# Attention and experts in one kernel: uses of PSUM ordered by places in time, experts' steps in several units, marks ahead only between neighbouring slots, last values in two halves

## The chip, the cores and the metric

The kernel runs on one core of a Trainium2 chip. The metric is the device time of one execution in microseconds (us). The core's engines are PE (matrix multiply, TensorE), DVE (VectorE), ACT (ScalarE), POOL (GpSimd) and SP, which here only issues DMAs. Each engine runs its own instructions in order, and semaphores connect them. PE writes to PSUM, DVE and ACT read it; POOL works on SBUF.

## The reference

The input x has 4 batches of 1024 tokens of 128 numbers; all is float32. It is normalized (xn), then goes through an attention with 16 heads of 64 and through 16 experts, and the two are multiplied:

```
scores = einsum('nbsd,nbSd->nbsS', K, Q) / sqrt(64);  scores = triu(scores)
scores = where(scores == 0, finfo(float32).min, scores)
attn   = softmax(scores, axis=-1)
v_down = einsum('nbss,nbsd->nbsd', attn, xn @ WV_down)     # the diagonal of attn alone
s      = xn + mean over heads of v_down @ WV_up
expert = (silu(xn @ gate.T) * (xn @ up.T)) @ down.T        # the two best experts of a token, weighted
out    = x + s * silu(expert)
```

Of the softmax only its diagonal is used, but its sum takes all scores of a row on and right of the diagonal. A score that is exactly 0 counts as masked, which is why each block of scores is compared with 0 before its largest element is sought.

## The kernel before

**Units and items.** A unit is a batch and a pair of heads (h0, h1); there are 32, eight to a batch. A unit has 12 items. Items 0 to 7 are one block of 128 rows of one head each, h0 and h1 in turn, 1024, 896, 768 and 640 columns wide (two items a width); items 8 to 11 hold a block of both heads side by side, 2 x 512, 2 x 384, 2 x 256 and 2 x 128. For an item PE multiplies K by Q (line 660, a head takes 64 of PE's 128 rows) and adds a masking triangle (lines 665, 666). DVE makes a mark of the zeros (`zero_mark`, line 871), adds it and takes each row's extreme in one pass (`masked`, `all_nmax`, line 881; "masking" from here on), and ACT takes the exponential with its row sum (line 606). Some items (`COPIED`) are first copied by ACT to SBUF as bf16 (line 590), and the mark is made from the copy.

**Slots.** PSUM is cut into four slots of 1024 columns. Everything that PE writes there is a use, and the uses take the slots in rotation, in the order of one list, `ORDER`: each use waits until the use four places before it has been read (`slot_free`). PE, DVE, ACT and, after the change, SP and POOL too walk through this one list. ACT makes the copies of a use and then the exponentials of the use three places back (`LEAD`).

**The other uses.** Q and K of the next unit (line 655, copied by ACT, line 538); N, L, R in units 0 to 2 (transposes, logits and ranks of the routing); V, T, D for the values of one tile of 128 tokens: V multiplies xn by WV_down (line 729), DVE scales it with the diagonal of the softmax (line 922), T transposes (735), ACT copies (555), D multiplies by WV_up (740) and DVE adds (927). X, G, G, H, Y are one group of eight expert tiles, ten groups in all: X transposes the gathered tokens (749), DVE copies (933); two G multiply by the gate and up weights (760), ACT takes a tanh (562), DVE makes the gate and the product (892, 898); H transposes (766), ACT copies (567); Y multiplies by the down weights (771) and ACT copies (572). S is the step from sums to probabilities: SP stores a unit's exponentials and reads the diagonal back, DVE inverts the sums, POOL does the rest (lines 431 to 440). F is one of eight final groups: POOL gathers the experts' results with eight indirect DMAs (line 450, `fetch`) and weighs them (458, 462, `weigh`), ACT takes a tanh (580), DVE multiplies (942, 946), POOL adds x (467), SP sends the result out.

**What sets the order.** `order()` puts each use behind an item of its unit, by hand: in units 9 to 18 `0 1 T 2 3 Q X 4 5 D 6 7 G G 8 9 K V H 10 11 Y`, in units 19 to 31 the same without X, G, H and Y. DVE makes the mark of item k + 1 ahead of the masking of item k, except where k + 1 is item 1, 10 or 0 (`LATE`). POOL's order of probabilities and final groups is written out as calls, and SP works unit by unit. Batch 3's values all come after the last unit.

Of the kernel before, what the change touches and what calls it, by code (L numbers as in the profile page):

```python
# [12 lines left out]
P = 128  # L13
# [18 lines left out]
MOE_UNIT = 9  # L32
RING = 2
# [7 lines left out]
LEAD = 3  # L41
FINAL = 4
# [13 lines left out]
COPIED = [3, 5, 7, 9]  # L56

LATE = [1, 10, 0]
# [5 lines left out]

def order():

    out = []
    for u in range(UNITS):  # L70
        b, hp = u // PAIRS, u % PAIRS
        turns = u - PAIRS - 1
        tile = u - PAIRS
        m = u - MOE_UNIT
        moe = 0 <= m < GROUPS
        here = [[] for _ in range(ITEMS)]
# [10 lines left out]
        if b and hp == 0:  # L87
            here[4].append(("S", b - 1))
        for g in range(FINALS):
            if u == final_unit(g):  # L90
                here[6].append(("F", g))
        if u == 0:
            here[1].append(("N", 1))
            here[2].append(("L", 0))
            here[4].append(("N", 2))
            here[5].append(("L", 1))
            here[7].append(("N", 3))
            here[8].append(("L", 2))
            here[10].append(("L", 3))
        if u == 1:  # L100
            here[1].append(("route", 0))
            here[8].append(("route", 1))
        if u == 2:
            here[1].append(("route", 2))
            here[6].append(("R", 0))
        for n in range(ITEMS):
            out.append(("item", ITEMS * u + n))
            if n == 3 and u + 1 < UNITS:
                out.append(("Q", u + 1))
            if n == 9 and u + 1 < UNITS:  # L110
                out.append(("K", u + 1))
            out += here[n]
    last = TILES - PAIRS
    out += [("T", last - 1), ("D", last - 1), ("F", 5), ("S", BATCH - 1)]
    for t in range(last, TILES):
        out.append(("V", t))
        if t > last:
            out.append(("T", t - 1))
        if t > last + 1:
            out.append(("D", t - 2))  # L120
        if t == last + 6:
            out.append(("F", 6))
    out += [("T", TILES - 1), ("D", TILES - 2), ("D", TILES - 1), ("F", 7)]
    return out


def final_unit(g):

    first = MOE_UNIT + GROUPS + 1
    return max(first + g, FINAL * (g + 1) + PAIRS) if g < 5 else None  # L130
# [3 lines left out]
ORDER = order()  # L134
TAKEN = [use for use in ORDER if use[0] in SLOTTED]


def slot_of(use):
    return TAKEN.index(use) % SLOTS


def program(nc, x, wq, wk, wvd, wvu, gate_w, gate_up_w, down_w, out, routed, expert_out, exps_dram):
    ctx = ExitStack()
    with ctx:  # L144
# [111 lines left out]
        def _(sp):  # L256
# [46 lines left out]
            for u in range(UNITS):  # L303
                m = u - MOE_UNIT
                if -1 <= m < GROUPS - 1:
                    load(m + 1)
                if 0 <= m < GROUPS:
                    store(m)
                for g in range(FINALS):
                    if final_unit(g) == u:  # L310
                        give_out(g)
                diagonals(u, u % SETS)
            for g in range(5, FINALS):
                give_out(g)
# [4 lines left out]
        def _(pool):  # L319
# [151 lines left out]
            for g in range(2):  # L471
                fetch(g)
                weigh(g)
# [512 lines left out]
```

## Time and profile before

| | us |
|---|---|
| median of three runs (1181.07 to 1189.49) | 1181.31 |
| the profiled execution | 1185.26 |
| its span, first to last instruction | 1183.3 |
| PE busy | 962.9 (81%) |
| DVE busy | 751.4 (63%) |
| ACT busy | 656.1 (55%) |
| POOL busy | 201.0 (17%) |

The profiled execution is 0.3% above the median. PE's busy time counts modelled ends of pipelined matmuls, so a busy PE is not PE at its peak; two matmuls of the two heads may run at once and are counted once. The granted clock is PE's share of 2.4 GHz, between 0.5 (1.2 GHz) and 1.0; its mean over the span is 0.857. Busy shares over the whole span mix the opening, units with and without experts, and the tail, so the rows are read by stretch.

### The profile page before, as it was taken

The page shows a single profiled execution, that of the slowest core. Times are in us where ns is not written, and L with a number is a line of the kernel's source. Part 1 is how long each engine was busy: PE and PEld are TensorE (multiplying, and loading weights), DVE is VectorE, ACT ScalarE, POOL GpSimd, SP SyncE. Part 2 cuts the span into 40 slices and gives each one's busy share as a digit, 9 for nine tenths or more (in the row PEclk, how much of TensorE's full clock was granted, in tenths as well). Part 3 has the DMA queues.
Part 4 walks back from the last instruction along what each step waited for, and adds up shares of the span by engine and source line. Part 5 has one row for each costly group of instructions (what it writes and reads, how often), then busy time and mean ns, then how long its engine had stood idle before and what let it go on. Part 6 is the DMA issues. An engine that isn't in the chain of part 4 may idle for free. (4 is left out here: it accounts for less than half of the span.)

```text
span 1183.3 us, 13404 instructions
## 1 busy us (share of the span) xinstructions
PE 962.9 (81%) x4289; PEld 566.1 (48%) x4290; DVE 751.4 (63%) x1607; ACT 656.1 (55%) x1319; POOL 201.0 (17%) x241
## 2 busy tenths in 40 slices
PE   4896889988887888788878887988886688888976
PEld 2553444444554545455545545544443244444555
DVE  7468788887455545555455455477775577788733
ACT  3455677776445444544454454476674576767622
POOL 1000687710000000000000000514002630060020
PEclk9677788888788868987787888699999799999789
DMA  9211022331022021021120210312111221121110
GB/s 330 79 37 36 37 66 88 101 87 55 0 72 71 1 72 54 18 72 54 19 72 1 72 54 1 84 41 63 45 46 50 69 53 37 37 81 37 37 45 18
DMA packets 117093, 67.71 MB, mean 57 GB/s; under 512 B 69408, under 2 KB 110368, under 8 KB 112672
## 3 DMA queue, kind: packets, MB, share of 16 engines
q1 hardware_dynamic: 112928, 58.47, 17.0%
q0 software_dynamic: 4096, 8.40, 2.5%
q8 instruction: 34, 0.56, 0.2%
q14 instruction: 35, 0.29, 0.1%
HBM read 16.52 MB, written 50.33 MB: 57 GB/s over the span
## 5 line engine op out<-in xcount | busy, mean ns | idle before, releaser
L660 PE MATMUL ps<-qT,kT 64*128 64x512 f32 (+3 forms) x1536 | 527.7, 594 | 84.5 <-DVE all_nmax L881 83.2
L606 ACT ACTIVATE ex<-masked,all_nmax 128x512 f32<-128x512 f32 (+7 forms) x512 | 392.6, 768 | 133.1 <-DVE all_nmax L881 125.6
L871 DVE TENSOR_SCALAR zero_mark<-ps 128x1024 bf16<-128x1024 f32 (+5 forms) x256 | 241.8, 954 | 289.6 <-PE ps L666 287.9
L881 DVE CUSTOM_DVE_ANT_0 masked<-ps,zero_mark 128x512 f32<-128x512 f32 (+7 forms) x512 | 370.0, 750 | 6.2 <-DVE zero_mark L871 3.3
L660 PEld LDWEIGHTS ps<-qT,kT 64*128 64x128 f32 x1536 | 225.0, 212 | 277.4 <-issue 154.9
L590 ACT ACTIVATE copied_sc<-ps 128x768 bf16<-128x768 f32 (+2 forms) x128 | 103.0, 805 | 131.4 <-PE ps L666 131.4
L871 DVE TENSOR_SCALAR zero_mark<-copied_sc 128x768 bf16<-128x768 bf16 (+2 forms) x128 | 50.7, 396 | 89.0 <-ACT copied_sc L590 88.4
L606 ACT ACTIVATION_READ_ACCUMULATOR ex<-masked,all_nmax 128x1 f32 x512 | 96.3, 188 | 0.0
L666 PE MATMUL ps<-swapped_tri,swapped_ident 64*128 64x128 bf16 x512 | 96.3, 233 | 0.0
L665 PE MATMUL ps<-tri_bf,ident_bf 64*128 64x128 bf16 x512 | 96.2, 233 | 0.0
L655 PE MATMUL ps<-xnT,wq_sb 128*128 128x512 f32 x128 | 72.3, 693 | 28.1 <-DVE all_nmax L881 27.1
L740 PE MATMUL ps<-wvu_sb,vT 128*128 128x128 f32 x512 | 81.7, 326 | 14.2 <-DVE all_nmax L881 13.0
L655 PE MATMUL ps<-xnT,wk_sb 128*128 128x512 f32 x128 | 71.3, 684 | 22.5 <-DVE all_nmax L881 20.3
L740 PEld LDWEIGHTS ps<-wvu_sb,vT 128*128 128x128 f32 x512 | 76.0, 236 | 18.5 <-DVE all_nmax L881 15.1
L450 POOL DMA_INDIRECT shared<-expert_out_dram,row_of x64 | 61.1, 954 | 135.1 <-DMA expert_out_dram<-shared 117.0
L555 ACT ACTIVATE vT<-ps 128x1024 f32<-128x1024 f32 x32 | 32.8, 1024 | 84.7 <-PE ps L735 84.7
L431 POOL TENSOR_TENSOR all_diag<-all_diag,all_esum 128x128 f32<-128x128 f32 x4 | 1.8, 455 | 434.5 <-DVE all_esum L914 431.9
L666 PEld LDWEIGHTS ps<-swapped_tri,swapped_ident 64*128 64x128 bf16 x512 | 44.6, 103 | 56.9 <-issue 44.7
L729 PE MATMUL ps<-wvd_sb,xnT 128*128 128x512 f32 x128 | 62.7, 615 | 4.9 <-DVE all_nmax L881 4.9
L421 POOL DMA_INDIRECT routed_dram<-xn,row_of x64 | 62.1, 971 | 19.4 <-issue 19.4
L665 PEld LDWEIGHTS ps<-tri_bf,ident_bf 64*128 64x128 bf16 x512 | 45.1, 105 | 40.7 <-issue 29.6
L655 PEld LDWEIGHTS ps<-xnT,wq_sb 128*128 128x128 f32 x128 | 24.1, 210 | 52.1 <-DVE all_nmax L881 32.5
(120 smaller groups left out, 690.2 us busy)
## 6 DMA issues: line engine op xcount, KB each, us to landing
exps_dram<-ex SPq DMA_DIRECT2D x32, 1024.0 KB, 3.9
routed_dram<-zero_row SPq DMA_DIRECT2D x1, 5120.0 KB, 26.3
xg<-routed_dram SPq DMA_DIRECT2D x10, 512.0 KB, 3.9
expert_out_dram<-shared SPq DMA_DIRECT2D x10, 512.0 KB, 3.2
x_sb<-x_dram SPq DMA_DIRECT2D x4, 512.0 KB, 5.3
out_dram<-x_sb SPq DMA_DIRECT2D x8, 256.0 KB, 2.3
gate_up_sb<-gate_up_dram SPq DMA_DIRECT2D x1, 1536.0 KB, 8.2
down_sb<-down_dram SPq DMA_DIRECT2D x1, 1024.0 KB, 8.9
```

The lines of the kernel that those rows point to most:

```text
L421: nc.gpsimd.indirect_dma_start(routed, bass.IndirectOffsetOnAxis(ap=row_of[:, k, t:t + 1], axis=0), xn[:, t, :], None).then_inc(sent[r], 16)
L450: nc.gpsimd.indirect_dma_start(yg[:, r, j, k, :], None, expert_out, bass.IndirectOffsetOnAxis(ap=row_of[:, k, FINAL * g + j:FINAL * g + j ...
L590: nc.scalar.activation(cut(copied_sc[:, c % RING, :], n, w), cut(place(use), n, w), ACT.Copy).then_inc(scores_copied, 1)
L606: ins = nc.scalar.activation(ex[:, s, h * SEQ + P * i:(h + 1) * SEQ], masked[:, n % MASKED, off:off + width(i)], ACT.Exp, bias=all_nmax[:, ...
L655: ins = nc.tensor.matmul(ps[:, at + half * BANK:at + (half + 1) * BANK], w, xnT[:, cols:cols + BANK], start=True, stop=True)
L660: nc.tensor.matmul(ps[:, at + lo:at + hi], kT[d, s, P * i:P * (i + 1)], qT[d, s, P * i + lo:P * i + hi], start=True, stop=lo > 0)
L665: nc.tensor.matmul(ps[:, at:at + P], ident_bf[d, :], tri_bf[d, :], start=False, stop=False)
L666: return nc.tensor.matmul(ps[:, at:at + P], swapped_ident[d, :], swapped_tri[d, :], start=False, stop=True)
L729: ins = nc.tensor.matmul(ps[:, at + half * BANK:at + (half + 1) * BANK], xnT[:, P * idx:P * (idx + 1)], wvd_sb[:, half * BANK:(half + 1) * ...
L740: ins = nc.tensor.matmul(ps[:, at:at + EMB], vT[:, idx % RING, k * P:(k + 1) * P], wvu_sb[:, k, :], start=(k == 0), stop=(k == PAIRS - 1))
L871: nc.vector.tensor_scalar(cut(zero_mark[:, n % 4, :], n, w), src, 0.0, NEG, ALU.is_equal, ALU.mult).then_inc(marked, 1)
L881: ins = nc.vector.tensor_tensor_reduce(out=masked[:, n % MASKED, off:off + width(i)], in0=place(("item", k), off, width(i)), in1=zero_mark ...
```

## The change

**A list sorted by time.** `order()` now gives each use a place in time, counted in units: item n of unit u stands at u + (n + 0.5)/12, the others at numbers of the tables `AT`, `MOE_AT`, `MOE_PACE` and so on, and the list is sorted by them. A group of experts has its X at 9.324 + 1.034 m and its other steps 0.498, 0.640, 1.146 and 1.386 units later, so that its five uses lie in two or three units and two groups overlap. An expert unit now reads `0 1 Q 2 T 3 X 4 D 5 H 6 7 8 Y K 9 G 10 V 11 G` (unit 10) to `0 G 1 Q 2 G T 3 4 D 5 6 7 X 8 H K 9 10 V 11 Y` (unit 18), a unit without experts `0 1 Q 2 T 3 4 D 5 6 7 8 K 9 10 V 11`. The experts reach to the end of unit 19.

**Marks.** DVE makes the mark of the next item ahead only if that item takes the very next slot; otherwise it makes it just ahead of its own masking. Each G is finished by itself (gate and product), no longer both after the second.

**Copies.** `COPIED` is now items 1, 4, 7, 8 and 11.

**Values of batch 3 in two halves.** Its probabilities come in two steps, after four pairs of heads (unit 28) and after eight, and its V, T, D are 16 half jobs of four pairs. Five of the first eight lie in units 28 to 31.

**Final groups.** F0 to F4 move from units 20, 21, 22, 24 and 28 to units 26 to 30; POOL follows the list and gathers one group ahead. SP follows the list too: a unit's exponentials are stored at item 2 of the next unit, and a result goes out at the next F.

**Inside an item** PE does the first 512 columns, the triangles, then the other columns; for items of both heads it does both heads' scores and then the triangles in turn.

The diff, cut to its core:

```diff
-MOE_UNIT = 9
+SAVE_AT = 2
+LOAD_UNIT = 8
-COPIED = [3, 5, 7, 9]
-
-LATE = [1, 10, 0]
+COPIED = [1, 4, 7, 8, 11]
+SPLIT = [(0, 0, 8), (1, 0, 8), (2, 0, 8), (3, 0, 4), (3, 4, 4)]
 def order():
-        if tile >= 0:
-            here[9].append(("V", tile))
-        if turns >= 0:
-            here[1].append(("T", turns))
-            here[5].append(("D", turns))
-        if moe:
-            here[3].append(("X", m))
-            here[7] += [("G", 2 * m), ("G", 2 * m + 1)]
-            here[9].append(("H", m))
-            here[11].append(("Y", m))
...
+    timed = [((k + 0.5) / ITEMS, ("item", k)) for k in range(ITEMS * UNITS)]
+    for u in range(1, UNITS):
+        timed += [(u - 1 + AT["Q"], ("Q", u)), (u - 1 + AT["K"], ("K", u))]
...
+    for i, (b, first, count) in enumerate(SPLIT):
+        start = PAIRS * b + first + count
+        pace = TAIL_PACE if start >= UNITS else 1.0 if count == PAIRS else HALF_PACE * SPLIT[i + 1][2] / 4
+        for t in range(ROWS):
+            at = start + AT["V"] + pace * t if start < UNITS else UNITS + 0.15 + pace * t
+            jobs.append((at, (ROWS * b + t, first, count)))
...
+    for m in range(GROUPS):
+        at = MOE_AT + MOE_PACE * m
+        timed += [(at, ("X", m)), (at + AT["G"], ("G", 2 * m)), (at + AT["G2"], ("G", 2 * m + 1)), (at + AT["H"], ("H", m)), (at + AT["Y"], ("Y", m))]
+    timed.sort()
...
+AT = dict(Q=0.184, K=0.766, N=[0.010, 0.701, 0.931], L=[0.436, 0.693, 0.711, 1.011],
+          route=[1.757, 1.957, 2.157], R=2.696, S=0.132, V=0.949, T=0.301, D=0.457,
+          G=0.498, G2=0.640, H=1.146, Y=1.386)
+MOE_AT, MOE_PACE = 9.324, 1.034
+HALF_PACE, TAIL_PACE, TAIL_T, TAIL_D = 0.612, 0.257, 0.272, 0.654
+FINAL_AT, FINAL_PACE = 26.460, 1.000
+FETCH_FROM, FETCH_PACE = 322, 12
...
         @block.sync
+            for kind, idx in ORDER:
+                if kind == "X" and idx + 1 < GROUPS:
+                    load(idx + 1)
+                elif kind == "Y":
+                    store(idx)
+                elif kind == "F" and idx:
+                    give_out(idx - 1)
+                elif kind == "item" and idx % ITEMS == SAVE_AT and idx >= ITEMS:
+                    diagonals(idx // ITEMS - 1, (idx // ITEMS - 1) % SETS)
...
         @block.gpsimd
+            for kind, idx in ORDER:
+                if kind == "S":
+                    probabilities(idx)
+                elif kind == "item" and idx >= FETCH_FROM and (idx - FETCH_FROM) % FETCH_PACE == 0 and ahead < FINALS:
+                    fetch(ahead)
+                    if ahead:
+                        weigh(ahead - 1)
+                    ahead += 1
...
         @block.tensor
+                if n < 2 * BIG:
+                    (h, i, _), = ITEM[n]
+                    scores(h, s, i, at, 0, BANK)
+                    triangle(h, 0, at)
+                    triangle(h, 1, at)
+                    scores(h, s, i, at, BANK, width(i)).then_inc(scores_ready, 1)
...
         @block.vector
                 if kind == "item":
-                    late = (idx + 1) % ITEMS in LATE
-                    if not late:
+                    if idx and PLACE[kind, idx] > PLACE[kind, idx - 1] + 1:
+                        mark(idx)
+                    if PLACE.get((kind, idx + 1)) == PLACE[kind, idx] + 1:
                         mark(idx + 1)
                     mask_max(idx)
-                    if late and idx + 1 < ITEMS * UNITS:
-                        mark(idx + 1)
                 elif kind == "G":
                     gate(idx)
-                    if idx % 2:
-                        hidden(idx - 1)
-                        hidden(idx)
+                    hidden(idx)
```

**How instructions move.** Line numbers of the changed kernel differ from those before.

DVE in an expert unit before, from the mark of item 4 to the mark of item 7 (L871 mark, L881 masking with its extreme, L933 copy of X, L927 end of D):

```order
L871 TENSOR_SCALAR zero_mark<-ps 128x768
L881 ISA masked,all_nmax<-ps,zero_mark 128x896
L881 ISA all_nmax 128x1
L933 COPY shared<-ps 128x1024
L871 TENSOR_SCALAR zero_mark<-copied_sc 128x768
L881 ISA masked,all_nmax<-ps,zero_mark 128x768
L881 ISA all_nmax 128x1
L871 TENSOR_SCALAR zero_mark<-ps 128x640
L881 ISA masked,all_nmax<-ps,zero_mark 128x768
L881 ISA all_nmax 128x1
L927 SCALAR_TENSOR_TENSOR xn<-ps,xn 128x128
L871 TENSOR_SCALAR zero_mark<-copied_sc 128x640
```

The mark of item 4 (768 columns) stands ahead of the masking of item 3 (896 columns), though PE does Q and X between the two items. DVE in an expert unit now (unit 10), from item 2 to the mark of item 5 (L889 mark, L899 masking, L958 copy of X, L952 end of D):

```order
L889 TENSOR_SCALAR zero_mark<-ps 128x896
L899 ISA masked,all_nmax<-ps,zero_mark 128x896
L899 ISA all_nmax 128x1
L889 TENSOR_SCALAR zero_mark<-ps 128x896
L899 ISA masked,all_nmax<-ps,zero_mark 128x896
L899 ISA all_nmax 128x1
L958 COPY shared<-ps 128x1024
L889 TENSOR_SCALAR zero_mark<-copied_sc 128x768
L899 ISA masked,all_nmax<-ps,zero_mark 128x768
L899 ISA all_nmax 128x1
L952 SCALAR_TENSOR_TENSOR xn<-ps,xn 128x128
L889 TENSOR_SCALAR zero_mark<-ps 128x768
```

Each masking there stands right behind its own mark, and X and D lie between items 3 and 4 and between 4 and 5.

PE in an expert unit before, from T to the start of item 4 (L735 T, L660 scores, L665 and L666 triangles, L655 Q, L749 X):

```order
L735 MATMUL ps<-ident,pair_buf 128x128 x8
L660 MATMUL ps<-qT,kT 128x512
L660 MATMUL ps<-qT,kT 128x384
L665 MATMUL ps<-tri_bf,ident_bf 128x128
L666 MATMUL ps<-swapped_tri,swapped_ident 128x128
L660 MATMUL ps<-qT,kT 128x512
L660 MATMUL ps<-qT,kT 128x384
L665 MATMUL ps<-tri_bf,ident_bf 128x128
L666 MATMUL ps<-swapped_tri,swapped_ident 128x128
L655 MATMUL ps<-xnT,wq_sb 128x512 x2
L749 MATMUL ps<-ident,xg 128x128 x8
L660 MATMUL ps<-qT,kT 128x512
```

Items 2 and 3, one of each head, are neighbours. PE now (unit 10), from T to the start of item 5 (L752 T, L665 scores, L672 triangles, L767 X, L758 D):

```order
L752 MATMUL ps<-ident,pair_buf 128x128 x8
L665 MATMUL ps<-qT,kT 128x512
L672 MATMUL ps<-tri_bf,ident_bf 128x128
L672 MATMUL ps<-swapped_tri,swapped_ident 128x128
L665 MATMUL ps<-qT,kT 128x384
L767 MATMUL ps<-ident,xg 128x128 x8
L665 MATMUL ps<-qT,kT 128x512
L672 MATMUL ps<-tri_bf,ident_bf 128x128
L672 MATMUL ps<-swapped_tri,swapped_ident 128x128
L665 MATMUL ps<-qT,kT 128x256
L758 MATMUL ps<-wvu_sb,vT 128x128 x8
L665 MATMUL ps<-qT,kT 128x512
```

Items 3 and 4 stand alone between T, X and D, and the triangles follow the first 512 columns.

POOL before, from the third batch's probabilities (unit 24) to the fourth final group (L431 to L440 probabilities, L450 gather, L458 and L462 weighing, L467 adding x):

```order
L431 TENSOR_TENSOR all_diag<-all_diag,all_esum 128x128
L432 TENSOR_SCALAR all_nmax<-all_nmax 128x128
L434 TENSOR_SCALAR all_esum<-all_diag 128x128
L436 TENSOR_TENSOR all_nmax<-all_nmax,all_esum 128x128
L440 TENSOR_TENSOR prob<-all_diag,all_nmax 128x16x8
L450 DMA shared<-expert_out_dram,row_of 128x128 x8
L458 TENSOR_TENSOR shared<-shared,top_w 128x1024
L462 TENSOR_TENSOR xg<-shared 128x512
L467 TENSOR_TENSOR x_sb<-x_sb,xg 128x512
```

Gather and weighing of the fourth group follow these probabilities directly. POOL now, from the end of the same probabilities (L449) to the end of the second group (L459 gather, L467 and L471 weighing, L476 adding x):

```order
L449 TENSOR_TENSOR prob<-all_diag,all_nmax 128x16x8
L459 DMA shared<-expert_out_dram,row_of 128x128 x16
L467 TENSOR_TENSOR shared<-shared,top_w 128x1024
L471 TENSOR_TENSOR xg<-shared 128x512
L476 TENSOR_TENSOR x_sb<-x_sb,xg 128x512
L459 DMA shared<-expert_out_dram,row_of 128x128 x8
L467 TENSOR_TENSOR shared<-shared,top_w 128x1024
L471 TENSOR_TENSOR xg<-shared 128x512
L476 TENSOR_TENSOR x_sb<-x_sb,xg 128x512
```

After them POOL gathers the first two groups in a row; a group's weighing comes behind the next one's gather.

## Rows read from the trace of the kernel before

**Rows 1.** Busy time by stretch: each engine, us busy (instructions), granted clock of PE.

```profile
core 0: us, PE busy (x) PEld busy (x) DVE busy (x) ACT busy (x) POOL busy (x), PEclk, DMA share, GB/s
...
33.10:142.60 109.50, 92.63 (x355) 52.06 (x356) 72.66 (x156) 59.07 (x124) 14.15 (x28) 0.71 0.11 31
142.60:282.10 139.50, 124.83 (x533) 65.64 (x533) 118.99 (x266) 106.63 (x229) 79.65 (x89) 0.85 0.27 80
282.10:750.10 468.00, 381.97 (x1637) 243.35 (x1634) 241.13 (x512) 220.57 (x433) 5.40 (x9) 0.81 0.16 47
750.10:893.80 143.70, 122.44 (x588) 64.92 (x587) 108.06 (x236) 96.91 (x199) 33.04 (x30) 0.97 0.17 46
893.80:940.90 47.10, 26.50 (x119) 13.85 (x116) 22.73 (x50) 19.38 (x42) 21.93 (x25) 0.78 0.19 50
940.90:1129.70 188.80, 162.58 (x796) 89.88 (x793) 144.67 (x321) 132.08 (x275) 33.75 (x31) 0.96 0.18 50
1129.70:1183.30 53.60, 38.35 (x233) 29.34 (x231) 17.06 (x24) 9.34 (x12) 9.14 (x10) 0.88 0.12 35
```

**Rows 2.** Busy time by stretch, Exp instructions of line 606 alone.

```profile
282.10:750.10 468.00, 133.72 (x323) 0.81 0.16 47
```

**Rows 3.** Waits, units 9 to 18: engine and line, total us, times, longest.

```profile
DVE zero_mark L871 <- PE ps L666: 197.5, 57, 6.8
```

**Rows 4.** Busy time by stretch, one unit of attention and values.

```profile
967.40:994.00 26.60, 23.34 (x120) 12.61 (x116) 20.70 (x47) 19.15 (x42) 0.00 (x0) 1.00 0.14 40
```

**Rows 5.** Costliest groups of instructions: busy us, mean ns, idle before and releasers.

```profile
L760 PE MATMUL ps<-gate_up_sb,shared 128*128 x160 | 36.1, 390 | 14.9 <-DVE all_nmax L881 14.2 <-issue 0.7
...
L771 PE MATMUL ps<-down_sb,shared 96*128 x160 | 32.9, 390 | 15.9 <-DVE pair_buf L922 15.9
...
L749 PE MATMUL ps<-ident,xg 128*128 128x128 f32 x80 | 10.4, 273 | 0.0
...
L933 DVE COPY shared<-ps 128x1024 f32<-128x1024 f32 x10 | 12.2, 1220 | 0.0
L898 DVE TENSOR_TENSOR hid<-ps,hid 128x384 f32<-128x384 f32 x20 | 10.2, 549 | 0.0
```

**Rows 6.** Instructions in order of time, the unit of rows 4.

```profile
969.84 1.98 PE L655 MATMUL ps<-xnT,wq_sb 128*128 128x512 f32 x4 [1.36 <-DVE all_nmax L881]
...
973.46 0.96 DVE L871 TENSOR_SCALAR zero_mark<-ps 128x768 bf16<-128x768 f32 x1 [2.36 <-PE ps L666]
...
980.70 1.14 PE L660 MATMUL ps<-qT,kT 64*128 64x512 f32 x4 [0.82 <-DVE all_nmax L881]
```

**Rows 7.** Groups of instructions by shape: marks of DVE, copies of ScalarE.

```profile
L871 DVE TENSOR_SCALAR zero_mark<-ps 128x1024 bf16<-128x1024 f32 x96 | 117.2, 1221 | 112.9 <-PE ps L666 111.9
...
L871 DVE TENSOR_SCALAR zero_mark<-copied_sc 128x896 bf16<-128x896 bf16 x32 | 15.4, 481 | 6.9 <-ACT copied_sc L590 6.9
...
L590 ACT ACTIVATE copied_sc<-ps 128x768 bf16<-128x768 f32 x64 | 51.7, 808 | 48.0 <-PE ps L666 48.0
```

**Rows 8.** Instructions in order of time, unit 24.

```profile
908.65 1.03 POOL L450 DMA_INDIRECT shared<-expert_out_dram,row_of  x1
...
923.42 0.63 ACT L580 ACTIVATE final_buf<-xg 128x512 f32<-128x512 f32 x1 [17.34 <-POOL xg L462]
```

**Rows 9.** Instructions in order of time, the tail.

```profile
1138.80 0.46 POOL L440 TENSOR_TENSOR prob<-all_diag,all_nmax 128x128 f32<-128x128 f32 x1
...
1145.94 1.95 PE L740 MATMUL ps<-wvu_sb,vT 128*128 128x128 f32 x16
...
1150.32 1.95 PE L740 MATMUL ps<-wvu_sb,vT 128*128 128x128 f32 x16
...
1174.27 0.29 DVE L927 SCALAR_TENSOR_TENSOR xn<-ps,xn 128x128 f32<-128x128 f32 x1 [1.49 <-PE ps L740]
```

**Rows 10.** DMA issues of the page: KB each, median us to landing.

```profile
exps_dram<-ex SPq DMA_DIRECT2D x32, 1024.0 KB, 3.9
```

More of the change, by code:

```diff
@@ L53, with segment @@
 ITEM = items()
-COPIED = [3, 5, 7, 9]
-LATE = [1, 10, 0]
+COPIED = [1, 4, 7, 8, 11]
 def width(i):
     return SEQ - P * i
+SPLIT = [(0, 0, 8), (1, 0, 8), (2, 0, 8), (3, 0, 4), (3, 4, 4)]
+def segment(job):
+    t, first, count = JOBS[job]
+    return SPLIT.index((t // ROWS, first, count))
 def order():
[L69 to L76, printed above, removed]
-        if tile >= 0:
-            here[9].append(("V", tile))
-        if turns >= 0:
-            here[1].append(("T", turns))
-            here[5].append(("D", turns))
-        if moe:
-            here[3].append(("X", m))
-            here[7] += [("G", 2 * m), ("G", 2 * m + 1)]
-            here[9].append(("H", m))
-            here[11].append(("Y", m))
[L87 to L124, printed above, removed]
@@ L127, in final_unit @@
-def final_unit(g):
-    first = MOE_UNIT + GROUPS + 1
-    return max(first + g, FINAL * (g + 1) + PAIRS) if g < 5 else None
+    timed = [((k + 0.5) / ITEMS, ("item", k)) for k in range(ITEMS * UNITS)]
+    for u in range(1, UNITS):
+        timed += [(u - 1 + AT["Q"], ("Q", u)), (u - 1 + AT["K"], ("K", u))]
+    for c in range(1, 4):
+        timed.append((AT["N"][c - 1], ("N", c)))
+    for c in range(4):
+        timed.append((AT["L"][c], ("L", c)))
+    for part in range(3):
+        timed.append((AT["route"][part], ("route", part)))
@@ new lines, in order @@
+    assert place_of["N", 3] < place_of["L", 3] < place_of["route", 0] and place_of["route", 2] < place_of["R", 0] < place_of["X", 0]
+    for m in range(GROUPS):
+        assert place_of["X", m] < place_of["G", 2 * m] < place_of["G", 2 * m + 1] < place_of["H", m]
+        assert m == 0 or place_of["Y", m - 1] < place_of["G", 2 * m]
+    for kind in ("N", "L", "route", "V", "T", "D", "X", "G", "H", "Y", "F"):
+        places = [n for n, (_, use) in enumerate(timed) if use[0] == kind]
+        numbers = [timed[n][1][1] for n in places]
+        assert numbers == sorted(numbers)
@@ L133 @@
+    return [use for _, use in timed], jobs, last_job
+AT = dict(Q=0.184, K=0.766, N=[0.010, 0.701, 0.931], L=[0.436, 0.693, 0.711, 1.011],
[5 more added lines that the diff above has]
+FETCH_FROM, FETCH_PACE = 322, 12
 SLOTTED = ("item", "Q", "K", "N", "L", "R", "V", "T", "D", "X", "G", "H", "Y")
-ORDER = order()
+ORDER, JOBS, LAST_JOB = order()
@@ L135 @@
 TAKEN = [use for use in ORDER if use[0] in SLOTTED]
+PLACE = {use: n for n, use in enumerate(TAKEN)}
 def slot_of(use):
-    return TAKEN.index(use) % SLOTS
+    return PLACE[use] % SLOTS
 def program(nc, x, wq, wk, wvd, wvu, gate_w, gate_up_w, down_w, out, routed, expert_out, exps_dram):
@@ L301, in give_out @@
                 sp.dma_start(out_t[:, FINAL * g:FINAL * (g + 1), :], x_sb[:, FINAL * g:FINAL * (g + 1), :]).then_inc(out_done, 16)
[L303 to L314, printed above, removed]
+            for kind, idx in ORDER:
[7 more added lines that the diff above has]
+                    diagonals(idx // ITEMS - 1, (idx // ITEMS - 1) % SETS)
+                elif kind == "item" and idx == ITEMS * LOAD_UNIT:
+                    load(0)
+                elif kind == "S" and idx == len(SPLIT) - 1:
+                    diagonals(UNITS - 1, (UNITS - 1) % SETS)
+            give_out(FINALS - 1)
             sp.wait_ge(out_done, 16 * FINALS)
```

150 lines of the change are left out of this document (84 added, 66 removed).

## The prediction

> **What bounds the kernel now.** I read the busy time by stretch first, because the shares over the whole span mix stretches with different limits. One unit is 16 rows of scores: 32 Exp records of ScalarE, so the stretch with 323 of them [rows 2] holds ten units. From [rows 1], us per unit: units 3 to 8 (attention alone) 139.5/6 = 23.3; units 9 to 18 (attention, values and experts) 468.0/10 = 46.8; units 19 to 31 without unit 24 (attention and values) (143.7 + 188.8)/12 = 27.7; unit 24 alone 47.1; and 53.6 of tail after the last Exp. Units 0 to 2 take 109.5.
>
> The expert stretch is the outlier. There PE is busy 382.0 of 468.0 at a granted clock of 0.81, that is, for part of the time at 1.2 instead of 2.4 GHz, while DVE works 241.1 only. In the value stretch PE is busy 285.0 of 332.5 at 0.97 and 0.96. Next I asked who waits in the expert stretch: DVE's marks wait 197.5 us for PE in 57 waits [rows 3], 3.5 us each. So DVE doesn't bound; PE is late, and DVE's order makes it worse. A mark of the next item stands ahead of the masking of this one, and where PE has other uses between the two items, DVE sits with a finished item whose slot PE will need. A value unit shows it by itself: 2.36 us of idle DVE ahead of the mark of item 4 (Q lies between items 3 and 4), and a like row of 2.37 ahead of that of item 6 (D lies between) [rows 6]. PE is 23.34 busy in this unit of 26.60 [rows 4].
>
> **The change, part by part.**
>
> *Experts' steps spread, marks ahead only between neighbours (units 9 to 19).* A group of experts costs 46.8 - 27.7 = 19.1 us over a value unit. Its work doesn't change: PE 36.1 + 32.9 + 10.4 + 10.4 (the transposes of line 766 cost what those of 749 do) = 89.8 over ten groups [rows 5], 9.0 each at clock 0.81, so 9.0 x 0.81 = 7.3 at full clock; and PE stands idle 15.9 and 14.9 us ahead of the last and the first matmuls of the ten groups [rows 5], 3.1 each, which I leave in since the register work ahead of them stays. The sum is 10.4. The bounds: DVE's own work, 12.2 + 10.2 + 10.1 (line 892 costs what 898 does) = 32.5, 3.2 a group [rows 5], if all of PE's hides; and 19.1 if nothing changes. I take 10.4, the value for a PE without waits, since PE is the busy engine in both stretches: a new gap between X, G, H and Y of half a unit or so covers the ScalarE copy or the tanh that each step waits for. That is (19.1 - 10.4) x 10 = 87 us saved. Where a G now stands alone between items, DVE waits for its tanh with the next item queued behind; PE has up to three slots to run on meanwhile.
>
> *Neighbours in the value work (units 9 to 31, 23 of them).* The Q now follows item 1, and DVE masks item 1 before it waits. The bounds are 0 and 2.36 + 2.37 + 0.4 (copies, below) = 5.1 us a unit. But PE has 26.60 - 23.34 = 3.3 us to give only [rows 4], and its new uses of slots (T between items 2 and 3, D between 4 and 5) cost some. I take half of the 3.3, 1.7: 23 x 1.7 = 39 us.
>
> *Five copied items instead of four.* 3712 columns a unit are copied instead of 3072. A mark from PSUM costs 1221 ns for 1024 columns, one from a copy 481 for 896; ScalarE pays 808 for 768 [rows 7]. For 640 more columns DVE saves (1.19 - 0.54) x 0.64 = 0.4 us, and ScalarE pays 0.7 a unit, of its idle time (in [rows 4] it works 19.15 of 26.60). If that cover is gone it costs up to 32 x 0.7 = 22 us. In units 3 to 8, where DVE works 119.0 of 139.5 [rows 1], I take 6 x 0.4 = 2; elsewhere it is in the line above.
>
> *The stall of unit 24.* POOL computes the third batch's probabilities, then issues eight gathers (the first at 908.65) and weighs them; ScalarE, already at the tanh of the fourth final group, waits 17.34 us for it, until 923.42 [rows 8]. The unit costs 47.1 - 27.7 = 19.4 over its like. After the change the final groups stand a unit apart from unit 26 on and POOL gathers one group ahead: 923.4 - 908.7 = 14.7 us of POOL's work against a unit of 26.6. So the stall goes: 19 us (bounds 0 and 19). Its five gathers of unit 26 to 30 land behind matmuls. If one is late, ScalarE waits, and behind it the copies of items, so PE.
>
> *Last values in halves.* The tail is 1129.7 to 1139.3 (sums stored, diagonal read back, probabilities), 35.0 us of eight tiles, one each 1150.32 - 1145.94 = 4.38, and 9.0 from the last D to the end [rows 1, 9]. Afterwards the first halves of five tiles run in units 29 to 31, so 5.5 tiles stay behind, part of one of them under the first 9.6 us: 5 x 4.38 = 22, with short waits 24. The tail becomes 9.6 + 24 + 9.0 = 43, 10 us less; the 2.5 tiles cost 0 to 11 us in units that PE nearly fills; I take 6. Net 4 (bounds -1 and 10). Eight more small DVE operations and a reciprocal lie in there too.
>
> *Opening, units 0 to 2.* The same waits ahead of marks (DVE works 72.7 of 109.5 [rows 1]) shrink, but the routing's DVE work stays whole: 4 us (bounds 0 and 10).
>
> *DMAs.* SP now issues a unit's store of sums at item 2 of the next unit and gives results out one group later. A store lands in 3.9 us [rows 10], and its buffer is wanted a unit later, so nothing; without that cover 32 x 3.9. The order inside an item (first half, triangles, second half) moves the same matmuls: within 0.2 us an item, I take nothing.
>
> *Pairs of heads.* Items of the two heads use 64 rows of PE each. Four half-array matmul records of 512 columns took 1.14 us where four whole-array ones took 1.98 [rows 6]: two heads run side by side. Before, four of the item pairs of a unit are neighbours; after, four in a value unit, about two in an expert unit, since X, H, G cut them apart. My sum has no term for that. The Trainium skill, "TensorE: Matmul & The Clock Gate", Part 3 (packing small matmuls), states that matmuls in different row groups run concurrently, which speaks against cutting the pairs; the row agrees. By it the sum would be the rival with pairs, below.
>
> **Sum.** 87 + 39 + 2 + 19 + 4 + 4 = 155 us. The profiled execution took 1185.26, its span 1183.3, and the median of the runs is 1181.31, 0.3% lower. 1185.3 - 155 = 1030, and 0.3% less is **1027**.
>
> **Rivals.**
> - *The expert stretch stays late* (0.15). PE still waits, its clock there stays near 0.81, and of the 19.1 a group only the two waits ahead of marks go, 4.7; and the ten units gain no 1.7. 1027 + (87 - 47) + 17 = 1084. For it: 22 uses of four slots in a unit, and each G holds a slot through matmuls, tanh and two DVE steps. Against it: in the value stretch 17 uses in 27.7 us go at 0.97.
> - *PE's waits go entirely* (0.06). DVE bounds: 3.2 a group instead of 10.4 (72 more) and 3.3 a unit instead of 1.7 (37 more): 918. Against it: PE's own busy time.
> - *The cut pairs cost* (0.08). Two pairs an expert unit at 1.98 - 1.14 = 0.84, over ten units: 17 us, 1044. By the Trainium skill, "TensorE: Matmul & The Clock Gate", Part 3, it would come out so.
> - *Slower: the clock falls in the value stretch* (0.03). Smaller pieces with more waits, so that units 19 to 31 are granted 0.81 as the expert stretch is today: PE's 285.0 us at 0.97 become 341, 56 more; the expert stretch and the units gain nothing; stall and tail still give 23. 1181 + 56 - 23 = 1214. It decides from a granted clock of about 0.90 there (285 x (0.97/0.90 - 1) = 22). For it: the row of the expert stretch, where more waits go with 0.81. Against: the waits of the value units shrink. The Trainium skill, "TensorE: Matmul & The Clock Gate", section "HAM oscillation", has PE return to half rate where it waits between bursts; the 0.81 agrees.
> - *The change doesn't do what it says* (0.03): slots are freed in the same rotation as before, so spreading moves the same waits to other places. Stall and tail alone: 1181 - 23 = 1158.
>
> **Numbers.** The forecast has 0.65. The range for 8 in 10 reaches to the first rival and, below, to part of the bound of the value units (23 x 3.3): 960 to 1105. Outside lie the second, the fourth and the last rival (0.12) and the ends of the unknown costs (0.08). About 1% is what a measurement of this kernel can tell from no change; all cases but the slower one lie below that, so faster 0.95, same 0.02 (parts of the last rival), slower 0.03.
>
> **What would show it.** Units 9 to 19 at 35 to 38 us each and a granted clock over 0.9 there; DVE's wait of its marks for PE falling from 197.5 to under 80; value units near 26, without the idle 2.4 us ahead of a mark after Q; no wait of ScalarE over 5 us ahead of a final tanh; a tail of 43. It is wrong if the expert units still take over 42, if PE's clock falls after unit 19, or if ScalarE waits at each final group.

## The result: 932.53 us, below the range

| | before | after |
|---|---|---|
| median of four runs | 1181.19 | 932.53 |
| ratio, 95% interval | | 0.7874, [0.7834, 0.7913] |
| the profiled execution | 1185.26 | 929.77 |
| its span | 1183.3 | 927.9 |

The forecast was 1027 with a range from 960 to 1105: right in sign, and 94 us too small a gain. One of the four runs after (993.32) was disturbed, at a granted clock of 0.829; the ratio leaves it out.

First the page of the changed kernel: span, busy time of each engine, and the granted clock of PE in 40 equal slices.

```profile
span 927.9 us, 13573 instructions
...
PE 862.9 (93%) x4289; PEld 462.6 (50%) x4290; DVE 748.8 (81%) x1624; ACT 662.4 (71%) x1359; POOL 201.9 (22%) x246
...
PEclk9679699999899999999999999999998999999978
```

DVE, ACT and POOL are as busy as before (751.4, 656.1 and 201.0 us). PE went from 962.9 to 862.9 busy, and its idle time from 220 to 65 us. Then the stretches, in the view of [rows 1]. They are opening, units 3 to 8, units 9 to 19 (the experts now reach into unit 19), units 20 to 31, tail, and last one unit of attention and values, the like of [rows 4]:

```profile
core 0: us, PE busy (x) PEld busy (x) DVE busy (x) ACT busy (x) POOL busy (x), PEclk, DMA share, GB/s
...
33.40:129.90 96.50, 84.64 (x347) 43.16 (x349) 70.11 (x154) 58.89 (x126) 11.28 (x21) 0.76 0.12 35
129.90:254.00 124.10, 118.01 (x532) 52.15 (x529) 115.27 (x267) 108.69 (x236) 82.38 (x96) 0.96 0.30 90
254.00:587.10 333.10, 329.23 (x1755) 191.24 (x1755) 262.20 (x558) 238.99 (x483) 2.27 (x5) 1.00 0.23 66
587.10:883.10 296.00, 286.82 (x1450) 146.87 (x1448) 260.38 (x571) 232.94 (x487) 93.55 (x93) 0.99 0.21 61
883.10:927.90 44.80, 28.35 (x166) 21.66 (x166) 14.56 (x29) 9.15 (x17) 8.52 (x10) 0.83 0.17 48
633.60:656.50 22.90, 22.78 (x117) 11.46 (x116) 20.39 (x47) 19.35 (x42) 0.00 (x0) 1.00 0.17 48
```

In the expert stretch PE is now busy 329.23 of 333.10 us at a clock of 1.00; in [rows 1] it was 382.0 of 468.0 at 0.81. In the value unit it is busy 22.78 of 22.90, against 23.34 of 26.60. Over the table the gain divides so, the prediction's terms beside it (units 9 to 19 took 498.7 before, units 20 to 31 348.9):

| stretch | before | after | gain | terms of the prediction |
|---|---|---|---|---|
| opening, units 0 to 2 | 109.5 | 96.5 | 13.0 | 4 |
| units 3 to 8 | 139.5 | 124.1 | 15.4 | 2 |
| units 9 to 19 | 498.7 | 333.1 | 165.6 | 87 + 11 x 1.7 = 106 |
| units 20 to 31 | 348.9 | 296.0 | 52.9 | 12 x 1.7 + 19 - 6 = 33 |
| tail | 53.6 | 44.8 | 8.8 | 10 |
| sum | | | 255.7 | 155 |

The waits of units 9 to 19 (engine and line, us in total, times, longest), the like of [rows 3]:

```profile
DVE zero_mark L889 <- PE ps L665: 22.1, 37, 2.0
```

197.5 us have become 22.1, and 2.4 more for marks that wait for a triangle (line 672), which now ends an item of both heads. The two matmuls of the experts, the like of [rows 5] (busy us, mean ns, idle time of PE before them and its releaser):

```profile
L778 PE MATMUL ps<-gate_up_sb,shared 128*128 x160 | 31.0, 337 | 2.3 <-issue 2.3
...
L789 PE MATMUL ps<-down_sb,shared 96*128 x160 | 20.4, 281 | 1.6 <-DVE all_nmax L899 1.6
```

The idle time ahead of them fell from 14.9 and 15.9 us to 2.3 and 1.6, and the matmuls themselves from 36.1 and 32.9 us to 31.0 and 20.4. The final groups' first tanh (line 582, which waited 17.34 us in [rows 8]) now leaves ScalarE idle 0.4 us in all; this row of the line's own view gives us and times:

```profile
  POOL xg L471: 0.4, 1
```

### The profile page after: what moved, and what is told of

It is laid out like the page before. It is cut to its first block and busy times, and to the rows that moved or that the text cites. A ratio compares the mean times of both kernels' runs of the same rounds, so it can differ in the third digit from the quotient of the medians.

```text
span 927.9 us, 13573 instructions
## 1 busy us (share of the span) xinstructions
PE 862.9 (93%) x4289; PEld 462.6 (50%) x4290; DVE 748.8 (81%) x1624; ACT 662.4 (71%) x1359; POOL 201.9 (22%) x246
## 5 line engine op out<-in xcount | busy, mean ns | idle before, releaser
L665 PE MATMUL ps<-qT,kT 64*128 64x512 f32 (+3 forms) x1536 | 492.3, 543 | 22.2 <-DVE all_nmax L899 21.8
L899 DVE CUSTOM_DVE_ANT_0 masked<-ps,zero_mark 128x512 f32<-128x512 f32 (+7 forms) x512 | 367.1, 751 | 12.2 <-DVE zero_mark L889 7.1
L889 DVE TENSOR_SCALAR zero_mark<-ps 128x896 bf16<-128x896 f32 (+4 forms) x224 | 213.4, 971 | 53.3 <-PE ps L665 47.2
L665 PEld LDWEIGHTS ps<-qT,kT 64*128 64x128 f32 x1536 | 171.5, 192 | 115.3 <-issue 54.8
L592 ACT ACTIVATE copied_sc<-ps 128x1024 bf16<-128x1024 f32 (+3 forms) x160 | 125.2, 784 | 103.5 <-PE ps L665 88.8
L889 DVE TENSOR_SCALAR zero_mark<-copied_sc 128x1024 bf16<-128x1024 bf16 (+3 forms) x160 | 65.3, 409 | 66.6 <-ACT copied_sc L592 66.0
L440 POOL TENSOR_TENSOR all_diag<-all_diag,all_esum 128x128 f32<-128x128 f32 (+1 forms) x5 | 2.1, 414 | 469.3 <-DMA all_diag<-exps_dram 469.3
L672 PEld LDWEIGHTS ps<-swapped_tri,swapped_ident 64*128 64x128 bf16 x512 | 39.5, 96 | 112.5 <-issue 107.6
L672 PE MATMUL ps<-tri_bf,ident_bf 64*128 64x128 bf16 x512 | 89.2, 220 | 0.0
L672 PE MATMUL ps<-swapped_tri,swapped_ident 64*128 64x128 bf16 x512 | 89.1, 220 | 0.0
L672 PEld LDWEIGHTS ps<-tri_bf,ident_bf 64*128 64x128 bf16 x512 | 39.5, 97 | 72.5 <-issue 67.7
L660 PE MATMUL ps<-xnT,wk_sb 128*128 128x512 f32 x128 | 66.7, 645 | 2.9 <-DVE all_nmax L899 2.9
L758 PE MATMUL ps<-wvu_sb,vT 128*128 128x128 f32 x512 | 66.7, 283 | 0.6 <-ACT vT L557 0.6
L660 PE MATMUL ps<-xnT,wq_sb 128*128 128x512 f32 x128 | 66.0, 640 | 0.8 <-ACT xnT L515 0.8
L758 PEld LDWEIGHTS ps<-wvu_sb,vT 128*128 128x128 f32 x512 | 61.1, 194 | 10.7 <-issue 10.0
L459 POOL DMA_INDIRECT shared<-expert_out_dram,row_of x64 | 60.9, 952 | 18.5 <-issue 17.5
L557 ACT ACTIVATE vT<-ps 128x1024 f32<-128x1024 f32 (+1 forms) x40 | 33.8, 848 | 31.0 <-PE ps L752 24.9
L942 DVE TENSOR_TENSOR pair_buf<-ps,prob 128x1024 f32<-128x1024 f32 (+1 forms) x40 | 40.2, 1007 | 18.7 <-POOL prob L449 8.3
```

What stands on the lines that cost most here:

```text
L459: nc.gpsimd.indirect_dma_start(yg[:, r, j, k, :], None, expert_out, bass.IndirectOffsetOnAxis(ap=row_of[:, k, FINAL * g + j:FINAL * g + j ...
L592: nc.scalar.activation(cut(copied_sc[:, c % RING, :], n, w), cut(place(use), n, w), ACT.Copy).then_inc(scores_copied, 1)
L660: ins = nc.tensor.matmul(ps[:, at + half * BANK:at + (half + 1) * BANK], w, xnT[:, cols:cols + BANK], start=True, stop=True)
L665: return nc.tensor.matmul(ps[:, at + lo:at + hi], kT[d, s, P * i:P * (i + 1)], qT[d, s, P * i + lo:P * i + hi], start=True, stop=lo > 0)
L672: return nc.tensor.matmul(ps[:, at:at + P], left[d, :], right[d, :], start=False, stop=part == 1)
L758: ins = nc.tensor.matmul(ps[:, at:at + EMB], vT[:, idx % RING, k * P:(k + 1) * P], wvu_sb[:, first + k, :], start=(k == 0), stop=(k == cou ...
```

## Experiments

The change has several parts, and the question is which of them gave 249 us. Kernels that begin with "b" are the kernel before with one thing changed, those with "a" the changed kernel with one thing undone.

**Marks alone (b_marks).** The kernel before, with its order, copies and tail, and the new rule for marks:

```diff
...
-                    late = (idx + 1) % ITEMS in LATE
-                    if not late:
+                    if idx and PLACE[kind, idx] > PLACE[kind, idx - 1] + 1:
+                        mark(idx)
+                    if PLACE.get((kind, idx + 1)) == PLACE[kind, idx] + 1:
                         mark(idx + 1)
                     mask_max(idx)
-                    if late and idx + 1 < ITEMS * UNITS:
-                        mark(idx + 1)
```

> The kernel before with the new rule for marks alone (ahead only between neighbouring slots); order, copies and work inside an item as before. Theory W (waits): the wait of DVE's marks for PE held slots back, and PE's idle time and its low clock come from that; then value units fall from 27.7 to about 24.5 and expert units from 46.8 to about 40, some 1070 us. Theory P (pairs): PE's own time fell because the new order inside an item lets the two heads' matmuls run side by side for longer; then this rule alone gives the 2.4 us waits back in part only, over 1130 us.

Measured: 952.25, ratio 0.8077 [0.8029, 0.8125], far below what either theory expected. Units 9 to 18 and the experts' two matmuls:

```profile
267.30:566.40 299.10, 297.46 (x1638) 191.13 (x1639) 239.58 (x512) 214.77 (x430) 3.36 (x6) 1.00 0.25 72
...
L761 PE MATMUL ps<-gate_up_sb,shared 128*128 x160 | 28.7, 333 | 0.3 <-issue 0.3
...
L772 PE MATMUL ps<-down_sb,shared 96*128 x160 | 20.5, 281 | 1.3
```

Ten units with experts take 299.1 instead of 468.0 us, in the old order with both G side by side. Half of the 169 us is PE's idle time (86.0 before, 1.6 now), half its busy time (382.0 to 297.5, at a clock of 1.00 instead of 0.81). Of the change's 249 us this rule alone gives 226. It is one rule for DVE, and DVE's own work is the same. What it removes is a mark that waits for an item behind other uses of PSUM, while the finished item before it holds its slot unmasked.

**The order without the rule (a_order_only).** The changed kernel with the old marks, the old order inside an item and the old copies:

```diff
-COPIED = [1, 4, 7, 8, 11]
+LATE = [1, 10, 0]
+COPIED = [3, 5, 7, 9]
...
-                    if idx and PLACE[kind, idx] > PLACE[kind, idx - 1] + 1:
-                        mark(idx)
-                    if PLACE.get((kind, idx + 1)) == PLACE[kind, idx] + 1:
+                    late = (idx + 1) % ITEMS in LATE
+                    if not late:
                         mark(idx + 1)
...
```

> The changed kernel with the old marks, old order inside an item and old copies: the new order of uses, final groups and halves alone. Theory W: expert units near 36, value units near 26, no stall of 17 us, about 1020 us. Theory P: PE's own time as before, about 1060.

Measured: 1334.2, ratio 1.1316 [1.1243, 1.139], far above what either theory expected. Units 9 to 19, and DVE's longest waits there:

```profile
316.60:846.80 530.20, 440.45 (x1756) 267.60 (x1754) 264.30 (x557) 238.32 (x472) 2.20 (x5) 0.77 0.15 43
...
DVE zero_mark L881 <- ACT copied_sc L594: 155.2, 43, 7.3
DVE zero_mark L881 <- PE ps L673: 108.3, 54, 5.5
```

The list sorted by time is 13% slower by itself: fewer items are neighbours in it, so more marks are made across other uses, 263 us of waits in this stretch. The order needs the rule, and the rule doesn't need the order.

**Later marks at fixed places (b_late) and at one (b_late4).** In the kernel before the mark follows the masking of the item before it, at every place where other uses lie between, or at item 4 alone. DVE then still makes it ahead of its own work on those uses.

```diff
-LATE = [1, 10, 0]
+LATE = [1, 10, 0, 2, 4, 6, 8]
```

> The kernel before, its list LATE longer by items 2, 4, 6 and 8: a mark whose item is no neighbour stands behind the masking of the item before, but still ahead of DVE's work for the uses between (X's copy, D's add, the two gates). Theory H (the held slot): what cost was that a finished item was masked late and PE waited for its slot; then this is nearly the new rule, 950 to 980 us. Theory B (work between): DVE parked at a mark also blocks the work between, on which PE's next steps hang; then over 1040.

Measured: 1037.58, ratio 0.8789 [0.8764, 0.8813], just under what theory B expected. Its value units take 23.8 to 25.6 us, as with b_marks (23.6 to 25.1). Its expert units take 32.6 to 40.6 against 29.9, and here is why:

```profile
269.90:648.90 379.00, 341.76 (x1639) 210.52 (x1636) 240.03 (x512) 214.50 (x432) 2.68 (x6) 0.86 0.20 56
...
DVE zero_mark L871 <- PE ps L666: 118.7, 53, 5.4
```

By the medians, masking the finished item first gives 143 us (1181.06 to 1037.58). The further 85 down to b_marks, nearly all in units with experts (379.0 instead of 299.1 us), come from letting DVE do its work on the uses between ahead of the waiting mark: X's copy, the gates, and V's scaling, for which PE still stands idle ahead of Y in b_late ("15.9 <-DVE pair_buf L922 15.9", as before; 1.3 in b_marks). How the 85 divide among them was not tried.

```diff
-LATE = [1, 10, 0]
+LATE = [1, 10, 0, 4]
```

> The kernel before, with one place changed: the mark of item 4 (behind the Q, which stands between items 3 and 4 in every unit) follows the masking of item 3. By the prediction's view that row alone holds 2.36 us of idle DVE a unit, of which PE can use half: 1181 less 31 x 1.2 = 37, about 1144. Theory of the starved PE: the place also lowers the granted clock, and the gain is 50 to 80: 1100 to 1130. Theory that the places stand in for one another (DVE waits at the next such place instead): under 20 gained, 1161 or more.

Measured: 1142.91 and 1162.04, two runs too far apart for a ratio. The lower is 39 us below the median of the kernel before that was measured along with it (1181.86), near the 37 worked out from the row, but one run settles none of the three theories.

**No mark ahead at all (b_never).** The kernel before, every mark directly ahead of its own masking:

```diff
-            mark(0)
...
-                    late = (idx + 1) % ITEMS in LATE
-                    if not late:
-                        mark(idx + 1)
+                    mark(idx)
                     mask_max(idx)
-                    if late and idx + 1 < ITEMS * UNITS:
-                        mark(idx + 1)
```

> The kernel before, with every mark directly ahead of its own item's masking: no mark runs ahead of the item before, not even between neighbours. Theory 1 (what costs is a mark ahead across other uses of a slot; a mark ahead of its neighbour hides only its own short drain): 952 to 975, at a granted clock of 0.94 or more. Theory 2 (running ahead is itself worth a lot where it is harmless): each of some 350 items pays the 0.1 to 0.3 us between its mark and its masking on DVE, 35 to 100 us where DVE has no slack: 985 to 1050.

Measured: 967.21, ratio 0.8171 [0.8114, 0.8229]; 15 us above b_marks, with intervals that just overlap. DVE's waits over the whole span:

```profile
DVE masked L881 <- issue: 53.6, 304, 0.5
...
DVE masked L881 <- DVE zero_mark L871: 14.1, 79, 0.5
```

Behind the mark just ahead of it the masking now stands idle 68 us in 383 short waits of 0.18 us (for 304 of them the profile names no releaser), and the time grew by 15 us only. The units with experts take the same as in b_marks (298.7 and 299.1 us for units 9 to 18). So a mark ahead of its neighbour hides little, small against what a mark across other uses cost.

**The stall of unit 24 (b_marks_f3).** b_marks, with the fourth final group one unit later:

```diff
-    return max(first + g, FINAL * (g + 1) + PAIRS) if g < 5 else None
+    return max(first + g, FINAL * (g + 1) + PAIRS) + (g == 3) if g < 5 else None
...
```

> The kernel before with the new marks and the fourth final group one unit later (unit 25 instead of 24): old order, old copies, old work inside an item, no halves. If the stall of unit 24 (44.3 us against 24) is ScalarE waiting for POOL's gather, it goes: 952 - 20 = 932 us, as fast as the whole change, with experts' steps in one unit. If it moves to another place: 945 to 952.

Measured: 932.21, ratio 0.7896 [0.7878, 0.7914]. Unit 24 falls from 44.3 to 23.9 us. With two edits, the rule and one number, the kernel before is as fast as the whole change (0.7874 [0.7834, 0.7913]), without the new order, halves, copies and SP's and POOL's lists.

**The order inside an item (b_inner, b_three, a_no_inner).** First the new one alone in the kernel before, next with the new marks and copies, then the changed kernel with the old one (the diff is the last of the three):

```diff
...
-                if n < 2 * BIG:
-                    (h, i, _), = ITEM[n]
-                    scores(h, s, i, at, 0, BANK)
-                    triangle(h, 0, at)
-                    triangle(h, 1, at)
-                    scores(h, s, i, at, BANK, width(i)).then_inc(scores_ready, 1)
...
+                for h, i, off in ITEM[n]:
+                    for lo, hi in ((0, min(BANK, width(i))), (BANK, width(i))):
+                        if lo < hi:
+                            scores(h, u % SETS, i, at + off, lo, hi)
+                    ins = triangle(h, at + off)
+                ins.then_inc(scores_ready, 1)
```

> The kernel before with the new order inside an item alone (first 512 columns, triangles, rest; both heads' triangles in turn). Theory W: the same matmuls, within 10 us of 1181. Theory P: PE's busy time falls by several us a unit, under 1120 us.

> The kernel before with the new marks, the new order inside an item and the new copies, all but the new order of uses. Theory W: nearly the marks alone, about 1060 us, expert units about 40 since G and G, H and Y still wait within a unit. Theory P: the sum of both effects, under 1020.

> The changed kernel with the old order inside an item. Theory P (pairs) says it is slower, 945 or more. Theory W with what the earlier runs showed (the new order inside an item alone made the kernel before slower by 47 us, and marks, copies and it together were 12 us behind the marks alone) says 932 or less, down to 915.

Measured: 1225.35, ratio 1.0393 [1.0363, 1.0423] in the kernel before, which neither theory expected; 964.26, 0.8179 [0.8096, 0.8261] with marks and copies, 12 us above b_marks, with intervals that overlap; 922.77, 0.7827 [0.7801, 0.7854] for the changed kernel without it, 10 us below the changed kernel, with intervals that also overlap a little. So it doesn't help anywhere. In the profiled runs of the changed kernel 4.9 of the 9 us lie in unit 25 alone (27.6 and 22.7 us, see the last section); the other units from 9 to 28 differ by 0.1 to 0.3 us each. In the kernel before it costs 47 us, and 35.5 of them lie in units 9 to 18 (503.5 instead of 468.0 us, at a granted clock of 0.74 instead of 0.81), where marks wait across other uses; why it does so stays open.

**The copies (a_no_copied).**

```diff
-COPIED = [1, 4, 7, 8, 11]
+COPIED = [3, 5, 7, 9]
```

> The changed kernel with the old four copied items. If DVE bounds where PE no longer waits: 32 units by 0.4 us, 945. If PE bounds: within 5 us of 932; if ScalarE's 0.7 us a unit cost, less than 930.

Measured: 968.34, ratio 0.82 [0.8183, 0.8216], above all that was expected. DVE's marks now wait 111.3 us for ScalarE's copies over the whole span (66.0 in the changed kernel):

```profile
DVE zero_mark L889 <- ACT copied_sc L592: 111.3, 95, 3.9
```

By stretch the 38.7 us between the two spans lie in units 3 to 8 (144.7 instead of 124.1) and the opening (105.0 instead of 96.5), and little in units 9 to 19 (3.1). The copies matter most in units 3 to 8, where DVE is busiest (115.27 of 124.10 us in the changed kernel); whether it is their choice or their number was not tried.

**One unit for the experts (a_one_unit).** The changed kernel with the old order inside an item, and all steps of a group in one unit, `0 1 Q 2 T 3 X 4 D 5 6 G G 7 8 H K 9 10 V 11 Y`:

```diff
-          G=0.498, G2=0.640, H=1.146, Y=1.386)
-MOE_AT, MOE_PACE = 9.324, 1.034
+          G=0.295, G2=0.300, H=0.440, Y=0.635)
+MOE_AT, MOE_PACE = 9.325, 1.000
...
```

> The changed kernel with the old order inside an item (922.77 us), but with all steps of a group of experts inside one unit, as before the change (the two G side by side, Y in the same unit); all else as there. Marks-alone theory: once marks go ahead only between neighbours it does not matter where the experts' steps stand; 29.9 us per expert unit as in the kernel before with the new marks, so the ten units differ by less than 1 us each: 913 to 933. Spreading theory: the gaps between X, G, H and Y cover ScalarE's tanh and copies, and pushing them together brings PE's waits back, 3 us or more per unit: over 950, with idle PE ahead of the G and Y matmuls.

Measured: 925.5, ratio 0.7835 [0.7785, 0.7884], the same as a_no_inner (0.7827 [0.7801, 0.7854]). Units 9 to 19:

```profile
254.70:587.40 332.70, 329.97 (x1759) 204.60 (x1757) 260.77 (x558) 240.30 (x483) 2.20 (x5) 1.00 0.23 66
```

332.7 us against 330.1 in a_no_inner: spreading the experts' steps over several units is worth nothing that can be measured once the marks follow the rule.

**No halves (a_no_halves).** The same base, with batch 3's values whole and all in the tail:

```diff
-SPLIT = [(0, 0, 8), (1, 0, 8), (2, 0, 8), (3, 0, 4), (3, 4, 4)]
+SPLIT = [(0, 0, 8), (1, 0, 8), (2, 0, 8), (3, 0, 8)]
...
-HALF_PACE, TAIL_PACE, TAIL_T, TAIL_D = 0.612, 0.257, 0.272, 0.654
+HALF_PACE, TAIL_PACE, TAIL_T, TAIL_D = 0.612, 0.514, 0.544, 1.308
...
```

> The changed kernel with the old order inside an item (922.77 us), but the last sixteen value tiles done whole after the last sums, as before the change. Prediction's step: the tail gains 10 us from the halves and the half tiles cost 6 in units 29 to 31, so 4 slower than 922.8: 924 to 930, tail 53 to 54. Rival: units 28 to 30 carry the half tiles at more than they save; then the units get back to about 23 us (4 us less each, 12 in all), the tail takes 9 to 10 more, and the time is 917 to 922.

Measured: 922.97, ratio 0.7818 [0.7752, 0.7883]: no difference. Units 28 to 31 and the tail without the halves, then the same two stretches of a_no_inner with them:

```profile
775.70:867.80 92.10, 84.61 (x453) 47.95 (x451) 82.50 (x186) 76.04 (x162) 49.05 (x45) 1.00 0.28 78
867.80:922.60 54.80, 37.91 (x234) 29.24 (x232) 17.05 (x24) 9.85 (x13) 9.15 (x10) 0.87 0.13 39
```

```profile
769.70:875.30 105.60, 100.07 (x522) 57.97 (x521) 91.37 (x198) 77.18 (x165) 51.15 (x50) 0.98 0.24 69
875.30:918.90 43.60, 27.22 (x166) 20.80 (x166) 14.47 (x29) 9.15 (x17) 8.51 (x10) 0.85 0.17 49
```

The halves take 11.2 us from the tail and put 13.5 into four units whose PE is busy 95%. Ahead of unit 28 both kernels do the same, and yet differ by 6.0 us (775.7 and 769.7), so a few us between two kernels show nothing.

## Why the prediction was wrong

- **The step that failed: PE's idle time was left standing.** The prediction took half of the 3.3 us that PE idles in a value unit, 1.7, since PE had only 3.3 to give and its new uses of slots would cost some, and for the experts it left the 3.1 us ahead of G and Y in, "since the register work ahead of them stays". In the unit of [rows 4] all of it went: 26.60 to 22.90, idle 3.26 to 0.12, busy time by another 0.6. Units 20 to 24 average 23.1, against 27.7: 4.6, inside the bound of 5.1 and far from 1.7. With 23.1 as base an expert group costs (333.1 - 11 x 23.1)/10 = 7.9 more, near the 7.3 that the prediction had for PE's matmuls at full clock. These two terms miss 23 x 2.9 + 10 x 2.5 = 92 of the 100 us between the sum and the measured gain; what units 0 to 8 gave beyond their terms (22 us) is mostly used up by the halves, unit 25 and the tail. The idle time was no cost of issuing: PE waited for slots that DVE had not freed, as the row ahead of G in [rows 5], "<-DVE all_nmax L881 14.2", said. Of the signs that it named, units 9 to 19 came out at 30.3 us each instead of 35 to 38, and value units at 23.1 instead of 26.
- **The wrong part got the credit.** For the 87 us of the experts the prediction argued with the new gaps between X, G, H and Y. In b_marks the group stands together as before, and the waits ahead of G and Y are 0.3 and 1.3; a_one_unit agrees. The mark that DVE makes across other uses was read correctly from [rows 3] and [rows 6] as a fault of DVE's order, but priced as a wait of 2.36 us at each of a few places; with these marks gone and nothing else changed (b_marks), PE's idle time in the expert stretch went from 86.0 to 1.6 us.
- **The clock.** It came out right: "a granted clock over 0.9", measured 1.00. It follows from the same waits. In one stretch of the same instructions PE was granted 0.81 with 86 us idle, and 1.00 with 1.6 us idle (b_marks). How much idle time it takes is not shown: the value unit of [rows 4] stood idle 3.26 of 26.60 us at 1.00. The Trainium skill, "TensorE: Matmul & The Clock Gate", section "A second HAM failure mode: psum-queue depth-cycling", describes a kernel that uses PSUM in turn and whose PE idles shortly but often between groups of matmuls, so that its clock goes up and down; these two traces agree with it.
- **Units 0 to 8.** Terms of 4 and 2, measured 13.0 and 15.4. Units 3 to 8 have Q and K too, so marks ahead of Q cost there as well (b_marks: 129.1 for these six units instead of 139.5), and the copies, taken at 2, are worth 20.6 in the new order (a_no_copied). Some 3 us in each of the two stretches may be chance: a_no_inner and a_no_halves do the same there and took 95.6 and 98.6, 126.1 and 128.7.
- **The stall of unit 24.** 19 us expected, and b_marks_f3 takes 20 us out by moving that group alone.
- **The halves.** The tail was right (10 less expected, 8.8 measured), but the half tiles cost 13.5 and not 6, so the part is worth nothing.
- **The order inside an item** was priced at nothing; by a_no_inner it costs up to 10.
- **The rivals.** "PE's waits go entirely" (918, with a chance of 0.06) was nearest. Its number was near by luck, as its bound was DVE's work; in fact PE is 99% busy in the expert stretch, DVE 79%. "The change doesn't do what it says" holds for the spreading alone: a_order_only moves the steps, and the waits grow. "The cut pairs cost" was priced at 1.7 us an expert unit. PE's score matmuls take 143.44 us in units 9 to 18 of b_marks, where the pairs are whole, 14.3 a unit; 133.68 in units 10 to 18 of a_one_unit, where they are cut, 14.9; and 168.42 in units 9 to 19 of the changed kernel, 15.3. So 0.5 us a unit is left for it with the old order inside an item, and 1.0 with the new. "The expert stretch stays late" and "the clock falls in the value stretch" did not come: the granted clock is 1.00 and 0.99 there.

The fastest medians measured here, 922.77 (a_no_inner), 922.97 (a_no_halves) and 925.5 (a_one_unit), are one and the same within their intervals.

## What to carry to other kernels

Where one engine frees the buffers of another, let it do first what frees a buffer, and only then wait for data that stands behind other uses of the same buffers; work ahead only across what comes next in the rotation. Price such a wait by the idle time of the engine that needs the buffers, all of it, together with the clock that this engine loses by idling, and not by the row of one wait. And before crediting a new order for a gain, run it without the rule that comes with it, and the rule without it.

## What the runs showed of the hardware

A mark from a copy, SBUF to SBUF in bf16, takes 453 ns in the mean for 768 columns. Next to POOL's weighing one took more than five times that. The changed kernel in unit 25 (start us, us, engine, line):

```profile
707.09 2.57 DVE L889 TENSOR_SCALAR zero_mark<-copied_sc 128x768 bf16<-128x768 bf16 x1 [0.58 <-ACT copied_sc L592]
707.51 1.92 POOL L467 TENSOR_TENSOR shared<-shared,top_w 128x1024 f32<-128x1024 f32 x1
```

It ends at 709.66, just behind POOL's operation (709.43). ScalarE and PE then waited for DVE, PE's granted clock in this unit was 0.88 (1.00 in the unit before), and the unit took 27.6 us where a_no_inner's, without such a meeting there, took 22.7. At 800.87 a mark of 1024 columns beside the same line of POOL took 2.31 us, against a mean of 494 ns. Marks from PSUM beside the same line kept their usual time (1.23 us for 1024 columns at 828.69 and 856.44, against a mean of 1223 ns). The Trainium skill, "SBUF — State Buffer", section "SBUF: two separate sides", says that POOL and those instructions of DVE that use two ports share a pair of ports as an exclusive lock that the first to start keeps for its whole instruction. The exclusion agrees with these rows; that the mark is such an instruction is inferred from them. Whether the first to start wins they don't settle: the first mark began 0.42 us ahead of the weighing and yet ended behind it, but each of the two marks began while POOL issued a gather (706.55 to 707.49 and 800.00 to 800.95), and the weighing followed within 0.02 us.
